# A selective-scan block on one core: stages placed anew around the lent PSUM banks, and D*u by diagonal matrices

**Profile.** The page is one execution under the profiler, slowest core; times in us unless marked ns, Lnnn a source line. Parts: engine busy times, 40 slices in busy tenths (PEclk is TensorE's granted clock), DMA queues, the critical chain, the costliest instruction groups (busy, mean ns, idle before and its releaser), DMA issues.

```text
span 438.2 us, 9081 instructions
## 1 busy us (share of the span) xinstructions
PE 391.3 (89%) x3652; PEld 282.4 (64%) x3652; DVE 354.3 (81%) x385; ACT 305.3 (70%) x437; POOL 323.9 (74%) x165
## 2 busy tenths in 40 slices
PE   8997598789998989799997999889998988989895
PEld 5543375557676766566676875666767777677773
DVE  3469287889788798978878799887878899898992
ACT  3458878468789769597695869587787779656520
POOL 2014395668879988667779988686969999999880
PEclk9999899899999999999998999999999999999999
DMA  8509510000145420000137510000118710000201
GB/s 275 193 3 327 202 50 0 1 0 2 8 145 193 168 75 1 1 1 27 4 122 238 194 50 2 1 1 24 8 32 258 257 57 1 1 25 1 73 1 48
DMA packets 25768, 33.70 MB, mean 77 GB/s; under 512 B 12800, under 2 KB 15616, under 8 KB 25728
## 3 DMA queue, kind: packets, MB, share of 16 engines
q1 hardware_dynamic: 25728, 33.13, 23.6%
HBM read 29.22 MB, written 3.90 MB: 76 GB/s over the span
## 4 chain that ended last, share of the span: by engine, by line
PE 31%; DVE 9%; POOL 9%; issue 8%; ACT 5%; POOLq 0%; DVEq 0%
PE y_ps L769 11%; POOL prod L589 7%; DVE h L1011 7%; PE work_ps L706 5%; PE dbu_two L757 4%; PE dbu_four L757 4%; POOL dtu L491 2%; ACT d_a L906 2%; PE work_ps L675 2%; DVE u L968 1%; PE dbu_four L670 1%; PE work_ps L666 1%; PE work_ps L701 1%; ACT sz L824 1%; DVE sz L1027 1%
## 5 line engine op out<-in xcount | busy, mean ns | idle before, releaser
L589 POOL TENSOR_TENSOR prod<-h,c_rep 128x1024 f32<-128x1024 f32 x127 | 298.3, 2376 | 73.6 <-DVE h L1011 72.6
L906 ACT ACTIVATE d_a<-dt,a_neg 128x512 f32<-128x512 f32 x256 | 177.3, 721 | 60.1 <-DVE h L1011 59.7
L1011 DVE TENSOR_TENSOR_SCAN h<-d_a,dbu_four 128x512 f32<-128x512 f32 x160 | 184.7, 1200 | 16.5 <-PE dbu_four L757 13.4
L769 PE MATMUL y_ps<-ident,prod 128*128 128x128 f32 x1024 | 136.5, 278 | 0.0
L1011 DVE TENSOR_TENSOR_SCAN h<-d_a,dbu_two 128x512 f32<-128x512 f32 x96 | 112.7, 1202 | 24.5 <-PE dbu_two L757 21.6
L769 PEld LDWEIGHTS y_ps<-ident,prod 128*128 128x128 f32 x1024 | 115.0, 142 | 26.7 <-issue 17.8
L757 PEld LDWEIGHTS dbu_two<-diag,dtu_rows 64*128 64x128 f32 x768 | 47.7, 190 | 26.4 <-issue 21.3
L757 PEld LDWEIGHTS dbu_four<-diag,dtu_rows 32*128 32x128 f32 (+1 forms) x1280 | 47.0, 186 | 27.1 <-issue 16.5
L757 PE MATMUL dbu_two<-diag,dtu_rows 64*128 64x128 f32 x768 | 56.8, 288 | 6.5 <-ACT sz L860 3.4
L757 PE MATMUL dbu_four<-diag,dtu_rows 32*128 32x128 f32 (+1 forms) x1280 | 56.1, 283 | 5.6 <-DVE h L1011 5.6
L666 PE MATMUL work_ps<-xn,w_x 128*128 128x512 f32 x48 | 25.4, 635 | 9.5 <-DVE u L968 7.3
(11 more groups left out here) (129 smaller groups left out, 318.6 us busy)
## 6 DMA issues: line engine op xcount, KB each, us to landing
c_rep<-c_dram SPq DMA_DIRECT2D x32, 512.0 KB, 4.8
diag<-diag_dram SPq DMA_DIRECT2D x24, 128.0 KB, 3.8
x_sb<-in_x_rows SPq DMA_DIRECT2D x4, 512.0 KB, 3.6
xt_sb<-in_x_cols SPq DMA_DIRECT2D x4, 512.0 KB, 4.2
out_cols<-xt_sb SPq DMA_DIRECT2D x8, 256.0 KB, 2.1
diag<-in_ada_w SPq DMA_DIRECT2D x3, 512.0 KB, 6.6
diag<-diag_dram SPq DMA_DIRECT2D x24, 64.0 KB, 2.4
diag_dram<-diag SPq DMA_DIRECT2D x8, 128.0 KB, 6.5
```

The source lines that it names most:

```text
L589: nc.gpsimd.tensor_tensor(prod[:, g % RP].rearrange("p n t -> p (n t)"), h[:, g % RH].rearrange("p n t -> p (n t)"), c_rep[:, j, :], ALU.m ...
L769: op = nc.tensor.matmul(y_ps[:, k * P:(k + 1) * P], lhsT=prod[:, g % RP, n, k * P:(k + 1) * P], rhs=ident[:], is_transpose=True, start=Fal ...
L906: nc.scalar.activation(d_a[:, i % RA, :], dt[:, q % RT, :], ACT.Exp, scale=a_neg[:, a_col:a_col + 1]).then_inc(da_ready, 1)
L1011: nc.vector.tensor_tensor_scan(h[:, g % RH, n, :], d_a[:, i % RA, :], dbu, 0.0, ALU.mult, ALU.add).then_inc(scan_done, 1)
```

**Starting point.**

| | value |
|---|---|
| median of 3 runs | 440.01 us |
| the profiled execution: its time / its span in the trace | 440.3 us / 438.2 us |
| busy TensorE / weight loads | 391.3 us (89%) / 282.4 us (64%) |
| busy VectorE | 354.3 us (81%); 256 scans of 1.20 us, and 48 taps, 16 gates |
| busy ScalarE | 305.3 us (70%); 256 exp of 0.72 us, 16 D*u scalings of 0.71 us |
| busy POOL | 323.9 us (74%); 127 products of 2.38 us, 15 dt*u of 1.28 us |
| mean granted TensorE clock | 0.988 of full speed |
| 40 to 50 us, busy TensorE / VectorE / ScalarE / POOL | 4.25 / 4.23 / 9.94 / 7.36 us |
| 260 to 270 us | 8.69 / 9.93 / 7.35 / 7.85 us |
| 300 to 310 us | 10.00 / 7.93 / 6.64 / 8.07 us |
| 370 to 380 us | 8.04 / 10.00 / 7.28 / 10.00 us |

**Reference program.**

```python
ada = silu(c) @ ada_w.T + ada_b                      # shift, scale, gate
xn = layernorm(x, ln_g, ln_b) * (1 + scale) + shift
x_in, z = split(xn @ in_proj_w.T)                    # 512 + 512 channels
u = silu(causal_conv(x_in, conv_w, 4 taps) + conv_b)
dt_r, B, C = split(u @ x_proj_w.T, [64, 80])         # 64 + 16 + 16
dt = softplus(dt_r @ dt_proj_w.T + dt_proj_b)
A = -exp(A_log)
# for each t: h = h * exp(dt_t * A) + (dt_t * u_t) * B_t ; y_t = sum_n h * C_t
y = (scan + u * D_param) * silu(z)
out = x + gate * (y @ out_proj_w.T)
```

**Patch.** D*u: at the start POOL makes four diagonal matrices of D (`d_diag`, 128x128 each), and `y_start` is a product of u with them in place of a transposing product with the identity of a u that ScalarE had scaled in place. In `before` and `lent` and in the positions: z stage 1 of batch 0 runs in the first prologue, in bank 4, in place of warm-up transposes; stages 2 and 3 use the work bank. The scaling of x (`xh`) of batch 1 goes from ScalarE to POOL, ahead of the products. For the later batches layer norm, xt and in stages begin earlier, dt*u of chunks 1 to 3 and their `du` stages are spread over the batch that uses them, and the z, xp, du and o stages have other positions or other banks. The diff, cut:

```diff
@@ first_prologue
-            put(-87.05, "pe", "warm", 4)
-            put(-86.9, "pe", "warm", 9)
+            put_stage(-87.05, "z", 1, 0, 0.1)
+            put(-85.8, "act", "z", 1, 0)
             for c in range(1, C):
                 put(5.5 + 2 * c, "pool", "dtu", c, 0)
-                put_shared(PASS * c - 6.7, "du", c, 0, 1.2)
-            put_shared(1.1, "z", 1, 0, 1.9)
-            put_borrowed(2.1, "z", 2, 0, 2.3, 4)
-            put_shared(3.5, "z", 3, 0, 1.9)
+                if c == 2:
+                    put_borrowed(PASS * c - 7.9, "du", c, 0, 1.2, 5)
+                else:
+                    put_shared(PASS * c - 6.7, "du", c, 0, 1.2)
+            put_shared(1.1, "z", 2, 0, 2.1)
+            put_shared(6.1, "z", 3, 0, 2.1)
@@ prologue
-                put(-64, "act", "xh", 0, b)
+                put(-84.9, "pool", "xh", 0, b)
             else:
                 for k in range(KT):
-                    put(front - 15 + 2 * k + 0.5, "dve", "stats", k, b)
-                put(front - 7.5, "dve", "mean", 0, b)
-                put(front - 7, "pool", "rstd", 0, b)
-                put(front - 2.5, "act", "xh", 0, b)
+                    put(front - 18 + 2 * k + 0.5, "dve", "stats", k, b)
+                put(front - 10.5, "dve", "mean", 0, b)
+                put(front - 10, "pool", "rstd", 0, b)
+                put(front - 6.5, "act", "xh", 0, b)
             for i in range(DC):
-                put_borrowed(front + (8.1 if first else 2.1) + 0.6 * i, "xt", i, b, 1.5, 4 + i)
+                put_borrowed(front + (8.1 if first else -3.9) + 0.6 * i, "xt", i, b, 1.5, (4 if first else 2) + i)
             for c in range(C):
-                put_shared(front + (9.9 if first else 4.6) + 4.4 * c, "in", c, b, 2.1, pace=0.9)
-            late = front + (35.1 if first else 30.1)
+                put_shared(front + (10.5 + 5 * c if first else 0.8 + 6.5 * c), "in", c, b, 2.1, pace=0.9)
+            late = front + (35.1 if first else 31.1)
...
-            for c in range(C):
-                put(soft + 2 + 1.7 * c, "pool", "dtu", c, b)
-                put_shared(soft + 4 + 1.7 * c, "du", c, b, 1.2)
+            put(soft + 2, "pool", "dtu", 0, b)
+            put_shared(soft + 4, "du", 0, b, 1.2)
+            put(front + U + 3.3, "pool", "dtu", 1, b)
+            put_shared(front + U + 5.3, "du", 1, b, 1.2)
+            put(front + U + 21, "pool", "dtu", 2, b)
+            put_borrowed(front + U + 24.1, "du", 2, b, 1.2, 5)
+            put(front + U + 35, "pool", "dtu", 3, b)
+            put_shared(front + U + 37, "du", 3, b, 1.2)
-            put_shared(front + (43.1 if first else 47.1), "z", 2, b, 2.6, pace=1)
-            put_borrowed(front + 60.1, "z", 3, b, 2.6, 2, pace=1)
+            put_shared(front + (43.1 if first else 42.1), "z", 2, b, 2.6, pace=1)
+            put_shared(front + (46.5 if first else 45.5), "z", 3, b, 2.6, pace=1)
@@ epilogue
-                put_shared(front + (25.5, 42.1)[i], "o", i, b, 4.8, "dve", pace=1.1)
+                put_shared(front + ((25.5, 53.3) if b + 2 < BATCHES else (10, 30))[i], "o", i, b, 4.8, "dve", pace=1.1)
@@ the loop over passes
-                put(q * PASS - (8 if b > 0 else 3) if q > 0 else -4, "act", "skip", c, b)
@@ gpsimd
+            pool.wait_ge(loaded_vec, 16)
+            for c in range(C):
+                d_col = vec[:, at["d_param"] + c:at["d_param"] + c + 1]
+                nc.gpsimd.tensor_tensor(d_diag[:, c, :], ident[:], d_col.broadcast_to([P, P]), ALU.mult).then_inc(d_diag_ready, 1)
+                elif what[0] == "xh":
+                    b = what[2]
+                    pool.wait_ge(rstd_ready, b + 1)
+                    for k in range(KT):
+                        op = nc.gpsimd.tensor_scalar(x_sb[:, k, :], x_sb[:, k, :], mean_var[:, k, 0:1], rstd[:, k:k + 1],
+                                                     ALU.subtract, ALU.mult)
@@ tensor, y_start
-                    pe.wait_ge(du_scaled, q + 1)
+                    if q < C:
+                        pe.wait_ge(d_diag_ready, c + 1)
+                    pe.wait_ge(u_ready, q + 1)
                         op = nc.tensor.matmul(y_ps[:, k * P:(k + 1) * P], lhsT=u_of(c, b)[:, k * P:(k + 1) * P],
-                                              rhs=ident[:], is_transpose=True, start=(k == 0), stop=False, skip_group_check=True)
+                                              rhs=d_diag[:, c, :], start=(k == 0), stop=False, skip_group_check=True)
@@ scalar
-                if kind == "skip":
...
-                    nc.scalar.activation(u_of(j, b), u_of(j, b), ACT.Copy,
-                                         scale=vec[:, at["d_param"] + j:at["d_param"] + j + 1]).then_inc(du_scaled, 1)
```

More of the change, by code:

```diff
@@ L79, in mamba_block @@
         ident_quarter = sb("ident_quarter", [P, P // 4])
+        d_diag = sb("d_diag", [P, C, P])
         diag = sb("diag", [P, RS, T])
@@ L172, in mamba_block @@
         rank_copied = sem("rank_copied")
-        du_scaled = sem("du_scaled")
+        d_diag_ready = sem("d_diag_ready")
         dtu_dve = sem("dtu_dve")
@@ L286, in prologue @@
                 put(-85, "pool", "rstd", 0, b)
-                put(-64, "act", "xh", 0, b)
+                put(-84.9, "pool", "xh", 0, b)
             else:
                 for k in range(KT):
-                    put(front - 15 + 2 * k + 0.5, "dve", "stats", k, b)
-                put(front - 7.5, "dve", "mean", 0, b)
-                put(front - 7, "pool", "rstd", 0, b)
-                put(front - 2.5, "act", "xh", 0, b)
+                    put(front - 18 + 2 * k + 0.5, "dve", "stats", k, b)
+                put(front - 10.5, "dve", "mean", 0, b)
+                put(front - 10, "pool", "rstd", 0, b)
+                put(front - 6.5, "act", "xh", 0, b)
             for i in range(DC):
-                put_borrowed(front + (8.1 if first else 2.1) + 0.6 * i, "xt", i, b, 1.5, 4 + i)
+                put_borrowed(front + (8.1 if first else -3.9) + 0.6 * i, "xt", i, b, 1.5, (4 if first else 2) + i)
             if b + 1 < BATCHES:
-                put(front + (9.5 if first else 3.5), "sp", "load_x", b + 1)
+                put(front + (9.5 if first else -2), "sp", "load_x", b + 1)
             for c in range(C):
-                put_shared(front + (9.9 if first else 4.6) + 4.4 * c, "in", c, b, 2.1, pace=0.9)
-            late = front + (35.1 if first else 30.1)
+                put_shared(front + (10.5 + 5 * c if first else 0.8 + 6.5 * c), "in", c, b, 2.1, pace=0.9)
+            late = front + (35.1 if first else 31.1)
             put_shared(late, "xp", 0, b, 4.4, pace=1)
@@ L360, in mamba_block @@
                     g = group_no(b, c, j)
-                    put(2 * g + 2 + SUM_LAG + (1.3 if j == 0 else 0), "pe", "sum", b, c, j)
+                    lag = SUM_LAG + (1.3 if j == 0 else 0) if q < BATCHES * C - 1 or j < 2 else 3.1
+                    put(2 * g + 2 + lag, "pe", "sum", b, c, j)
                     put(2 * g + 2, "pool" if g < G - 1 else "dve", "prod", b, c, j)
@@ L386, in mamba_block @@
             put(UNITS + (-7.1 + 1.1 * c if c < C - 1 else SUM_LAG + 5), "pe", "o", 0, last, c)
-            put(UNITS + (-3.8 + 1.1 * c if c < C - 1 else SUM_LAG + 5.1), "pe", "o", 1, last, c)
+            put(UNITS + (-3.8, -2.2, 3.3, SUM_LAG + 5.1)[c], "pe", "o", 1, last, c)
         for i in range(DC):
@@ L392, in mamba_block @@
         for pos, _, kind, j, b, lag, reader, pace in sorted(waiting):
-            pos = max(pos, free + 0.1)
+            pos = max(pos, free + (0.5 if pos > 0 else 0.1))
             put_stage(pos, kind, j, b, pace)
@@ L412, in mamba_block @@
         own = {("xt", 0): work_ps[:], ("xt", 1): spare[3], ("in", 0): y_ps[:], ("in", 1): spare[2],
-               ("in", 2): spare[4], ("in", 3): spare[5], ("z", 0): spare[1], ("xp", 0): work_ps[:],
+               ("in", 2): spare[4], ("in", 3): spare[5], ("z", 0): spare[1], ("z", 1): spare[4], ("xp", 0): work_ps[:],
                ("bct", 0): spare[3], ("dt", 0): spare[2], ("dt", 1): y_ps[:], ("dt", 2): work_ps[:],
@@ L416, in mamba_block @@
         before = {("in", 0): ("ada", 0), ("xp", 0): ("xt", 0), ("bct", 0): ("xt", 1),
-                  ("dt", 0): ("in", 1), ("dt", 1): ("in", 0), ("dt", 2): ("xp", 0), ("dt", 3): ("dt", 1), ("du", 0): ("z", 0)}
+                  ("dt", 0): ("in", 1), ("dt", 1): ("in", 0), ("dt", 2): ("xp", 0), ("dt", 3): ("dt", 1), ("du", 0): ("z", 0), ("z", 1): ("in", 2)}
+        lent[0, 0] = [("z", 1, 0)]
         bank_of = {}
@@ L604, in _ @@
                         nc.gpsimd.tensor_tensor(shift_rows[:], minus_mean[:], rstd[:], ALU.mult).then_inc(shift_ready, 1)
+                elif what[0] == "xh":
[4 more added lines that the diff above has]
+                                                     ALU.subtract, ALU.mult)
+                    op.then_inc(xh_ready, 1)
                 elif what[0] == "dtu":
@@ L716, in _ @@
                     for _ in range(what[1]):
```

(6 more changed lines are left out.)

**Forecast.** VectorE was taken to set the pace, so what mattered was how long scans wait for PSUM banks. The terms 440.0 - 6.5 - 7.5 + 2 gave 428; predicted 428.5 us, range 420 to 438.

**Effect.** Change in run time: +6.3%.

The change made the kernel slower: 467.66 us (465.06 to 469.3, 4 runs) against 439.63 us in the same session, a ratio of 1.0632 (95% interval 1.057 to 1.0693), some 28 us. The profiled execution spans 467.5 us.

The account below looks back on a forecast made before the run.

Parts of the forecast that it names:

- The step that failed: Middle batches: wider placing, D*u without its ScalarE pass and dtu spread out take 2.5 us off each of three batches, 7.5 us.
- TensorE has the same count of 128-column products for D*u, so I book nothing for it: D*u on TensorE: the diagonal form needs as many 128-column products as before, so no cost was counted.
- The start: POOL waits for the vectors and makes four diagonals before rstd; first transposes move from 11.06 to about 13 us, 2 us lost.
- Batch 0: A z stage made before the first scan frees its borrowed dbu_two bank; 6.5 us of an 8.55 us scan wait gained.
- The way to slower: Freed bank only uncovers busy TensorE, re-placed stages queue in the one work bank, late start added: 443 us; slower 0.08.
- xh on POOL: POOL scales x of batch 1 before its products begin: four 128x256 passes of some 0.6 us, costing nothing there.
- The sum: Whole kernel: 440.0 - 6.5 - 7.5 + 2 = 428; predicted 428.5 us.
- The 307 us of scans: VectorE: 256 scans of 1.20 us make 307 us of the 438.2 us span and set the pace.

**Why the prediction was wrong.**

The forecast was 428.5 us and the measured time 467.66 us; before it was 439.63 us in the same session.

- **Main cause: at four places in ScalarE's list a copy slipped behind a silu block; the edit that put it back gained 20.5 us.** The change moved the `in` stages (the products that make x_in) of batches 2 and 3, which run during batches 1 and 2, earlier, and it keeps stages in the one work bank 0.5 instead of 0.1 of a position apart. Together that pushed two `yt` stages (the transposed output of a pass) of each middle batch so far back that ScalarE's copy of them stands behind a silu instead of ahead of it. For the silu of z that is a table load, the silu and the load back, 4.5 us; for the silu of u an exp tile with two more loads stands there too, and 6.4 us lie ahead of the copy. TensorE's next instruction needs the bank that this copy frees, TensorE works through its list in order, and so it stood still for 3.9 to 4.2 us at four places; over the 4.5 to 5.4 us after that the granted clock was 0.50 to 0.65, and VectorE's scans waited 5.7 to 6.7 us each. With only the silu blocks put back behind those copies (two position numbers), the kernel took 447.12 us instead of 467.66. That edit also saves four table loads at the u blocks; the two z places, where nothing but the order changes, make 9.5 of the 18.7 us that the four passes gave back. With the blocks put ahead of the copies in the kernel before, that took 467.14 us against 439.26, and with fewer table loads than it had.
- **The step that failed** is "wider placing, D*u without its ScalarE pass and dtu spread over the batch should take 2.5 us off each of three batches". Batches 1 and 2 grew by 16 and 18 us, the last by 3.7 us. The step added up engine work and idle time, and did not look at which item stands behind which in each list. The old trace had the two things to be compared, the copy at 263.32 us and the block at 267.38, and the positions in the code, worked out with the queue for the work bank, say which side each will be on.
- **"TensorE has the same count of 128-column products for D*u, so I book nothing for it": wrong.** A real fp32 product leaves two records where a transposing one leaves one (128 against 64, 18.3 against 10.8 us busy), and each needs its weights loaded (16.7 against 7.9 us). The hint was in the page before, where `xn` times `w_x` stands as 48 records of 128x512 for 24 products. With D*u by diagonals alone and the start kept as it was, the kernel before took 443.73 us, 1.0% more; with D*u put back in the changed kernel, that took 464.08 instead of 467.66 us. How the second record makes that time is only partly seen: in the first of these kernels batches 1 and 2, in which TensorE is 93% busy, grew by 0.3 us together, and batch 3 by 2.9 us, 2.1 of them in the one pass whose D*u ran at the lower clock. The 11.4 us taken off ScalarE gained nothing that the times show. "TensorE: Matmul & The Clock Gate" of the Trainium skill, section "Terms", has the transpose mode four times faster for fp32; measured here, a real product is two records for one and 1.05 to 1.16 us for 0.60 to 0.66 us a pass, a factor below two, and the measurement decides.
- **The start: mechanism right, and its size for the first transposes too.** 2 us were forecast for POOL building the diagonals ahead of `rstd`. POOL waited for the vectors and built the diagonals until 10.8 us, as the timeline after shows, and `rstd` ran 4.04 us later than before's 6.76. The first transposes moved from 11.06 to 13.29 us, against about 13 forecast. In the kernel before with diagonals, building them later brought the first scan from 37.8 back to 35.6 us. In the trace of the whole change the first scan came 3.4 us late, at 39.1 us: the granted clock was 0.65 from 36 to 40 us there, and the 16 records of the products that it waits for took 1.99 us instead of 1.16.

```profile
9.37 1.47 POOL L591 TENSOR_TENSOR d_diag<-ident,vec 128x128 f32<-128x128 f32 x4 [6.66 <-DMA vec<-in_vectors]
10.80 1.02 POOL L613 TENSOR_TENSOR rstd<-var_eps,minus_half 128x4 f32<-128x4 f32 x1
```

- **Batch 0: right.** 6.5 us were forecast from making a z stage before the first scan, so that the lent bank is free early; the first pass became 6.3 us shorter. The scan that had waited 8.55 us now follows its neighbour in the list. Batch 0 as a whole became 10 us shorter; the other 3.5 us are in its third and fourth pass, were not forecast, and no run takes them apart. After, VectorE's timeline:

```profile
47.55 2.33 DVE L1023 TENSOR_TENSOR_SCAN h<-d_a,dbu_two 128x512 f32<-128x512 f32 x2
49.80 1.20 DVE L1023 TENSOR_TENSOR_SCAN h<-d_a,dbu_four 128x512 f32<-128x512 f32 x1
51.64 3.44 DVE L1023 TENSOR_TENSOR_SCAN h<-d_a,dbu_four 128x512 f32<-128x512 f32 x3 [0.65 <-ACT d_a L918]
```

- **The way to slower** that was named, stages queueing in the one work bank, has the right place and the wrong size (443 us): it counted the time in the bank, and not what the queueing does to an order that must hold on another engine. With D*u as before and the silu blocks put back, the placement alone took 442.97 us, 0.57% (0.35 to 0.79) more than before: its gain in batch 0 is eaten by batches 1 and 2. That this is also 443 us is luck: the late start that the 443 us counted in is not in this kernel. Part of the loss is seen as taps that wait for a copy which the silu block has held up; how much, no run shows.
- **xh on POOL** (the scaling of x for batch 1) was priced at 0.6 us a pass from the rate of the products; it took 1.3 us (5.2 us for four), but ended at 37.1 us, before the first scan at 39.1, so that no product waited for it.
- **The sum:** the terms add up to 428.0 us, and 428.5 was given. The 307 us of scans are 256 times 1.20; as each scan starts a little before the last one's end, the page has them as 297.4 us busy. Neither changes the outcome.

**What to carry to other kernels.**

When engines work through lists in a fixed order, moving a stage is judged by its neighbours: list for each engine what stands just ahead of and behind every item that another engine waits for, and look for a long item (here a pair of table loads with a silu between, 4.5 us) that has slipped in front of it. Keep some distance between such a block and the copies around it, and work the order out again after every change of a spacing: here the copy fell 0.5 of a position behind the start of the z block, and with the old spacing it would have been 0.02 ahead. Look also for an exp tile that has got between a table load and the function it is for. Price an fp32 product by the records that the trace has for it, not by the program's calls: a real product and a transposing one of the same shape stand as two records and one.

**What the runs showed of the hardware.**

- A stretch of four microseconds without work on TensorE was followed by 4.5 us at a granted clock of 0.50, and 3.95 us of waiting became a gap of 6.73 us for the engine that TensorE feeds. At another place 3.94 us of waiting were followed by 4.8 us at 0.65, and the gap was 5.74 us.
- A real 128x128 fp32 product is two records of 0.27 us with 0.19 us of weight load each; as a transpose it is one of 0.27 us with 0.14 us of load (medians at D*u).
- An exp tile between the load of the silu table and the silu cost two more loads, 2.57 us of ScalarE each time.
- The silu block of z took 4.52 us from the first table load to the copy behind it: 1.28 + 1.91 + 1.28 us and next to nothing between. "ScalarE: Activation LUTs" of the Trainium skill, section "What ACT_TABLE_LOAD costs", has 1283 ns for the load, which agrees, and another 1380 ns of drain for every switch of set, which this trace doesn't show: the first load began 0.01 us after the exp ahead of it, and the silu 0.02 us after the load's end.
- On POOL a 128x256 pass with two operands by partition took 1.3 us, as long as a 128x512 product of two tensors (1.27 us); on ScalarE the same pass took 0.6 us before.
